# A graph-attention kernel: last strips, tail and order of the strip loop rearranged together

**Profiler page.** The page is one execution under the profiler, slowest core; times in us unless marked ns, Lnnn a source line. Parts: engine busy times, 40 slices in busy tenths (PEclk is TensorE's granted clock), DMA queues, the critical chain, the costliest instruction groups (busy, mean ns, idle before and its releaser), DMA issues.

```text
span 924.6 us, 14987 instructions
## 1 busy us (share of the span) xinstructions
PE 713.4 (77%) x5007; PEld 577.6 (62%) x5007; DVE 788.5 (85%) x790; ACT 696.0 (75%) x1187; POOL 286.9 (31%) x164
## 2 busy tenths in 40 slices
PE   1507687988978888988988887987988987769883
PEld 1506476777766766776766766766776766644431
DVE  3886789989999999989999999999989996535885
ACT  0498667977977977967977977977976977746883
POOL 1000202242132242231342242242242232125885
PEclk8657979999999999999999999999999999988997
DMA  9999999999999999999999999999999997927222
GB/s 246 329 374 394 373 350 372 351 359 371 350 368 371 372 371 371 365 349 370 373 371 370 372 371 371 371 371 371 371 371 372 358 274 207 253 41 189 58 58 58
DMA packets 224101, 294.93 MB, mean 319 GB/s; under 512 B 4545, under 2 KB 218049, under 8 KB 224065
## 3 DMA queue, kind: packets, MB, share of 16 engines
q1 hardware_dynamic: 214848, 290.27, 91.7%
q0 software_dynamic: 9216, 4.20, 3.8%
HBM read 281.80 MB, written 12.65 MB: 318 GB/s over the span
## 4 chain that ended last, share of the span: by engine, by line
PE 40%; issue 16%; ACT 14%; DVE 11%; DMA 8%; POOL 5%; SPq 4%; ACTq 0%; POOLq 0%; DVEq 0%
PE ps L450 31%; ACT ps L534 13%; PE ps L418 7%; DMA arena<-in_adj 5%; DVE arena L622 5%; POOL arena L404 4%; DMA sums<-arena 3%; DVE ps L627 3%; SPq L347 3%; DVE arena L605 1%; PE ps L437 1%; SPq L332 1%; POOL arena L408 1%; PE ps L425 1%; DVE arena L626 1%
## 5 line engine op out<-in xcount | busy, mean ns | idle before, releaser
L534 ACT ACTIVATE ps<-ps,arena 128x1024 f32<-128x1024 f32 x512 | 555.9, 1086 | 180.7 <-DVE arena L626 111.0
L450 PE MATMUL ps<-ident,arena 128*128 128x128 f32 x4096 | 559.8, 284 | 75.9 <-ACT ps L534 57.8
L450 PEld LDWEIGHTS ps<-ident,arena 128*128 128x128 f32 x4096 | 463.0, 145 | 162.2 <-ACT ps L534 138.8
L605 DVE TENSOR_TENSOR arena<-arena 128x3072 f32<-128x3072 f32 (+2 forms) x115 | 359.3, 3125 | 13.8 <-DMA arena<-in_adj 10.6
L391 POOL DMA_INDIRECT sums<-arena x64 | 175.3, 2738 | 530.1 <-DVE arena L661 230.8
L418 PE MATMUL ps<-ident,arena 128*128 128x128 f32 x512 | 75.0, 295 | 104.5 <-DVE ps L627 61.8
L418 PEld LDWEIGHTS ps<-ident,arena 128*128 128x128 f32 x512 | 62.4, 152 | 111.4 <-issue 67.2
L622 DVE TENSOR_REDUCE arena<-ps 128x1 f32<-128x1024 f32 x64 | 78.3, 1224 | 44.4 <-PE ps L418 42.7
L534 ACT ACTIVATION_READ_ACCUMULATOR ps<-ps,arena 128x1 f32 x512 | 100.4, 196 | 0.0
L601 DVE TENSOR_TENSOR arena<-arena 128x3072 f32<-128x3072 f32 (+2 forms) x23 | 71.8, 3123 | 14.6 <-DMA arena<-in_adj 14.6
L627 DVE SCALAR_TENSOR_TENSOR ps<-ps,arena 128x1024 f32<-128x1024 f32 x64 | 82.1, 1282 | 0.3 <-issue 0.3
(11 more groups left out here) (76 smaller groups left out, 202.3 us busy)
## 6 DMA issues: line engine op xcount, KB each, us to landing
arena<-in_adj SPq DMA_DIRECT2D x160, 1536.0 KB, 14.9
arena<-in_adj SPq DMA_DIRECT2D x16, 512.0 KB, 7.1
arena<-in_adj SPq DMA_DIRECT2D x8, 1024.0 KB, 11.1
sums<-arena SPq DMA_DIRECT2D x1, 4160.0 KB, 22.3
arena<-sums SPq DMA_DIRECT2D x8, 512.0 KB, 7.2
out<-arena SPq DMA_DIRECT2D x16, 256.0 KB, 2.3
sums<-arena POOLq DMA_INDIRECT x64, 8.4
w_sb<-in_L_gnn_W SPq DMA_DIRECT2D x1, 256.0 KB, 2.7
```

What stands on the lines that cost most here:

```text
L450: mm = pe.transpose(turned_ps[n % 2][:, m, :], piece(i, r, nq)[:, m, q * P:(q + 1) * P], ident[:, :])
L534: act.activation(turned_ps[n % 2], turned_ps[n % 2], ACT.Exp, scale=KAPPA, bias=cert[:, i, q, G:G + 1], accum_out=cert[:, i, q, r:r + 1]). ...
L605: dve.tensor_tensor(acc_of(nq), acc_of(nq), piece(i, r, nq), ALU.max).then_inc(f_acc, 1)
```

**Old kernel.**

| what | value |
|---|---|
| median of 3 runs | 926.92 us (926.0 to 927.3) |
| profiled execution: its time, its span | 926.4 us, 924.6 us |
| TensorE / VectorE / ScalarE / GpSimd busy | 713.4 / 788.5 / 696.0 / 286.9 us |
| mean granted TensorE clock | 0.933 |
| HBM read, written | 281.80 MB, 12.65 MB |

**Reference program.**

```python
# x: 8192 x 128, W: 4 x 128 x 128
h = relu(layernorm(x))
proj = einsum('nf,hfo->hno', h, W)
scores = leaky_relu(s_src[:, :, None] + s_tgt[:, None, :])   # 4 x 8192 x 8192
attn = softmax(adj[None] + scores, axis=1)
vals = elu(einsum('hij,hjo->hio', attn, proj) + h[None])
out = x + vals.mean(axis=0)
```

**Modification.** Seven things are rearranged. (1) The last strip's pieces go into the unused two thirds of the slots of the strip before it, with semaphores of their own. (2) The loads of x for the output are issued between the reads of the sums instead of ahead of the last scatters. (3) The index work of the last strips is placed at earlier chunks. (4) The tail's banks are opened sooner, the check moves to another bank, and 15 transposes without a use run before the first sums are turned. (5) `EARLY` becomes 0, so that the first maxima of a strip are turned ahead of its first chunks; in one place they are turned ahead of the last chunk of the strip before. (6) The order of the first nine chunks of a wide strip changes (`FRONT`). (7) The first set of a wide strip's first two pieces is compared while the last column maximum of the strip before is being turned (`first_set_max`), and the second running maximum moves ahead of `find_same`.

```diff
+    FRONT = [(0, 0), (1, 0), (2, 0), (0, 1), (1, 1), (0, 2), (2, 1), (1, 2), (2, 2)]
-    check_ps = c["psum"][1][:, 512:1024]
+    check_ps = c["psum"][3][:, 512:1024]
...
+        if last_strip(g, i):
+            return ring[:, slot(former_of(g, i)[1], r), RT * (WIDE - P):RT * WIDE].rearrange("p (t j) -> p t j", t=RT)
...
+        if nq == NQ:
+            return FRONT + [(r, q) for r in range(LEAD, G) for q in range(nq)]
...
-    IDX_AT = {1: 2, 2: 5, 3: 8}
-    SUM_AT = {1: 3, 2: 8, 3: 13}
-    COPY_AT = {1: 4, 2: 9, 3: 15}
-    EARLY = 2
+    IDX_AT = {1: 1, 2: 2, 3: 8}
+    SUM_AT = {1: 2, 2: 4, 3: 13}
+    COPY_AT = {1: 2, 2: 5, 3: 15}
+    SOON = {STRIPS - 3: (6, 9, 10)}
+    NEXT_AT = {STRIPS - 3: NQ * G - 1, STRIPS - 2: 13}
+    EARLY = 0
+    WARM = 15
... sync
+                    if last_strip(g, i):
+                        sp.dma_start(piece(g, i, r), adj_r[r, :, :, cols]).then_inc(f_end[r], 16)
+                        continue
...
-            for k in range(RING - LAST_SLOT):
-                sp.dma_start(x_rows[k], x_t[:, k * XT:(k + 1) * XT, :]).then_inc(t_x, 16)
             sp.wait_ge(f_added, NT * 16)
             for k in range(G):
                 sp.dma_start(agg[:, k * RT:(k + 1) * RT, :], sums_t[:, k * RT:(k + 1) * RT, :]).then_inc(t_agg[k], 16)
+                if k % 2 == 1:
+                    sp.dma_start(x_rows[k // 2], x_t[:, k // 2 * XT:(k // 2 + 1) * XT, :]).then_inc(t_x[k // 2], 16)
... tensor, strip
-                turn_maxima(g, i, 0)
+                if not known(g) or Q not in [S + 1 for S in NEXT_AT]:
+                    turn_maxima(g, i, 0)
...
+                    if known(g) and Q in NEXT_AT and n == NEXT_AT[Q]:
+                        turn_maxima(*latter_of(g, i), 0)
... tensor, tail
+            pe.wait_ge(f_added, NT * 16)
+            for n in range(WARM):
+                pe.transpose(agg_ps[0][:, n % QUAD * P:(n % QUAD + 1) * P], ident[:, :], ident[:, :])
+            turn_sums(0)
             pe.wait_ge(g_d, CHECKS)
-            open_banks(1)
-            pe.wait_ge(f_rows, STRIPS)
-            turn_sums(0)
             turn_sums(1)
... vector, strip
+                    if q == nq - 1 and not last_strip(g, i) and split(*after):
+                        first_set_max(*after)
                     column_max(g, i, q)
...
                     piece_max(*after, 1)
+                    if not soon:
+                        piece_max(*after, 2)
                 if not first_strip(g, i):
                     find_same(*before)
... vector, tail
-            fill(2)
-            dve.wait_ge(t_x, 16 * (RING - LAST_SLOT))
```

More of the change, by code:

```diff
@@ L202, in peaked_path @@
     f_in = [sem(f"slot{n}_landed") for n in range(RING)]
+    f_end = [sem(f"last_strip{r}_landed") for r in range(G)]
     f_turn = sem("chunk_turned")
@@ L207, in peaked_path @@
     f_acc = sem("pieces_max")
+    f_acc0 = sem("first_set_of_two_pieces_max")
     f_max = sem("substrip_max")
@@ L227, in peaked_path @@
     t_stage = sem("tail_sums_staged")
-    t_x = sem("tail_x_landed")
+    t_x = [sem(f"tail_x{k}_landed") for k in range(RING - LAST_SLOT)]
     t_part = sem("tail_quarters_ready")
@@ L264, in subs, with split @@
         return WIDTHS[number(g, i)] if known(g) else NQ
+    def split(g, i):
+        return subs(g, i) == NQ and (not known(g) or number(g, i) >= 2)
     def sets_to(g, i):
@@ L285, in landed, with wait_landed, piece @@
         return g * (16 * BODY * G // RING) + 16 * ((i * G + r) // RING + 1)
-    def piece(i, r, nq):
+    def wait_landed(engine, g, i, r):
+        if last_strip(g, i):
+            engine.wait_ge(f_end[r], 16)
+        else:
+            engine.wait_ge(f_in[slot(i, r)], landed(g, i, r))
+    def piece(g, i, r):
+        nq = subs(g, i)
+        if last_strip(g, i):
+            return ring[:, slot(former_of(g, i)[1], r), RT * (WIDE - P):RT * WIDE].rearrange("p (t j) -> p t j", t=RT)
         return ring[:, slot(i, r), 0:RT * nq * P].rearrange("p (t j) -> p t j", t=RT)
@@ L316, in added_before, with index_at @@
             engine.wait_ge(f_added, sets_to(*former_of(g, i)) * 16)
-    IDX_AT = {1: 2, 2: 5, 3: 8}
-    SUM_AT = {1: 3, 2: 8, 3: 13}
-    COPY_AT = {1: 4, 2: 9, 3: 15}
-    EARLY = 2
+    def index_at(g, i):
+        if known(g) and number(g, i) in SOON:
+            return SOON[number(g, i)]
+        nq = subs(g, i)
+        return IDX_AT[nq], SUM_AT[nq], COPY_AT[nq]
+    IDX_AT = {1: 1, 2: 2, 3: 8}
[4 more added lines that the diff above has]
+    EARLY = 0
     CHECKS = 20
+    WARM = 15
     with nc.Block() as block:
@@ L340, in strip @@
                 for r in range(G):
+                    cols = bass.ds(sets_to(g, i) * P, nq * P)
+                    if last_strip(g, i):
+                        sp.dma_start(piece(g, i, r), adj_r[r, :, :, cols]).then_inc(f_end[r], 16)
+                        continue
                     if not (known(g) and Q * G + r < RING):
@@ L345, in strip @@
                         sp.wait_ge(s_stat, 1)
-                    cols = bass.ds(sets_to(g, i) * P, nq * P)
-                    sp.dma_start(piece(i, r, nq), adj_r[r, :, :, cols]).then_inc(f_in[slot(i, r)], 16)
+                    sp.dma_start(piece(g, i, r), adj_r[r, :, :, cols]).then_inc(f_in[slot(i, r)], 16)
                 if known(g) and Q == 0:
@@ L382, in former @@
                 nq, Q = subs(g, i), number(g, i)
-                pool.wait_ge(f_exp, at(g, i, nq * G) + 2)
-                pool.tensor_copy(hist[:, bass.ds(sets_to(g, i), nq), :], cert[:, i, 0:nq, :]).then_inc(f_kept, 1)
+                if not last_strip(g, i):
+                    pool.wait_ge(f_exp, at(g, i, nq * G) + 2)
+                    pool.tensor_copy(hist[:, bass.ds(sets_to(g, i), nq), :], cert[:, i, 0:nq, :]).then_inc(f_kept, 1)
                 pool.wait_ge(f_rows, Q + 1)
@@ L447, in turn_chunk @@
                 if q == 0:
-                    pe.wait_ge(f_in[slot(i, r)], landed(g, i, r))
+                    wait_landed(pe, g, i, r)
                 for m in range(RT):
-                    mm = pe.transpose(turned_ps[n % 2][:, m, :], piece(i, r, nq)[:, m, q * P:(q + 1) * P], ident[:, :])
+                    mm = pe.transpose(turned_ps[n % 2][:, m, :], piece(g, i, r)[:, m, q * P:(q + 1) * P], ident[:, :])
                 mm.then_inc(f_turn, 1)
             def strip(g, i):
-                nq = subs(g, i)
-                turn_maxima(g, i, 0)
+                nq, Q = subs(g, i), number(g, i)
+                if not known(g) or Q not in [S + 1 for S in NEXT_AT]:
+                    turn_maxima(g, i, 0)
                 for n in range(EARLY, nq * G):
@@ L460, in strip @@
                     if not first_strip(g, i):
-                        if n == IDX_AT[nq]:
+                        if n == index_at(g, i)[0]:
                             turn_idx(*former_of(g, i))
-                        if n == SUM_AT[nq]:
+                        if n == index_at(g, i)[1]:
                             sum_same(*former_of(g, i))
+                    if known(g) and Q in NEXT_AT and n == NEXT_AT[Q]:
+                        turn_maxima(*latter_of(g, i), 0)
                 if not last_strip(g, i):
@@ L500, in _ @@
             strips_of(pe, strip)
+            pe.wait_ge(f_up, NT)
+            open_banks(2)
             turn_idx((STRIPS - 1) // BODY, (STRIPS - 1) % BODY)
@@ L504, in _ @@
             pe.wait_ge(f_exp, NT * G + 2)
+            open_banks(0)
+            open_banks(1)
+            pe.wait_ge(f_rows, STRIPS)
             pe.wait_ge(g_d, 1)
             pe.matmul(check_ps[:, 0:2 * H], ones[:, :], wsq[:, :], start=True, stop=True).then_inc(g_n, 1)
-            pe.wait_ge(f_up, NT)
-            open_banks(0)
-            open_banks(2)
             pe.wait_ge(g_d, CHECKS - 2)
             pe.transpose(check_ps[0:1, 0:P], bad[:, 0:1], ident[:, :]).then_inc(g_b, 1)
+            pe.wait_ge(f_added, NT * 16)
+            for n in range(WARM):
+                pe.transpose(agg_ps[0][:, n % QUAD * P:(n % QUAD + 1) * P], ident[:, :], ident[:, :])
+            turn_sums(0)
             pe.wait_ge(g_d, CHECKS)
-            open_banks(1)
-            pe.wait_ge(f_rows, STRIPS)
-            turn_sums(0)
             turn_sums(1)
@@ L535, in strip @@
                                    accum_out=cert[:, i, q, r:r + 1]).then_inc(f_exp, 1)
-                    if not first_strip(g, i) and n == COPY_AT[nq]:
+                    if not first_strip(g, i) and n == index_at(g, i)[2]:
                         copy_sum(*former_of(g, i))
@@ L563, in fill @@
             def fill(w):
-                act.wait_ge(t_open, 1 if w % 3 == 0 else 3)
+                act.wait_ge(t_open, 2 + w % 3)
                 if w >= 3:
@@ L587, in _ @@
                 k = w * 2 // QUAD + 2
+                if (w + 2) % 3 != 2 and 3 <= w + 2 < PAIRS:
+                    fill(w + 2)
                 if w % 2 == 1 and k < NT // QUAD:
                     stage_sums(k)
-                if (w + 2) % 3 != 2 and 3 <= w + 2 < PAIRS:
```

(52 more changed lines are left out.)

**Outcome.** The edit saved 2.3% of the run time.

The changed kernel takes 904.81 us (median of 4 runs, 904.16 to 905.15), against 926.46 us before in the same session: a ratio of 0.9773, with a 95% interval of 0.9746 to 0.9799. The profiled execution has a span of 903.2 us, 21.4 us shorter. VectorE is busy for 788.6 us as before, ScalarE for 696.2 us; TensorE's busy time falls from 713.4 to 689.4 us, though it has 15 more instructions, and its mean granted clock (the share of full speed that its clock was given) rises from 0.933 to 0.964.

A forecast was written before the change was run, and what follows sets the result against it. The prediction took VectorE to bound the wide strips at 33.1 us each, and the last scatters and GpSimd's pace the end. Gains of 22 + 13 + 1, or 36 us, gave 891 us, range 880 to 911 us.

The forecast's parts named there:

- VectorE decides: Wide strips: with ScalarE's loop at about 32 us, VectorE sets 33.1 us a strip, about 22 us less over 19 strips.
- main doubt: Wide strips: whether the loads can follow the shorter strip, at 382 GB/s.
- ScalarE's wait for the first bias: Each wide strip: turning the maxima first should cut ScalarE's standstill from 3.7 us to about 1.3 us.
- The slower way that the forecast feared: Wide strips: earlier third bias and no early chunks make ScalarE wait anew, 35.1 us a strip, about 929 us; slower 0.06.
- 7 us from the moved loads: Six last scatters: moving loads of x and the last strip away from the first two saves 7 us.
- 6 us from earlier starts: Kernel's end: earlier indices and the last strip's early load start the scatters sooner, worth 6 us.
- 1 us from the projections: Tail: transposes without a use shorten the first projections by 1 to 2 us, counted as 1 us.
- 22 + 13 + 1: Whole kernel: wide strips 22 us, last scatters 13 us, first projections 1 us; 36 us less, 891 us.

The follow-up runs named there:

- the ends alone: Changed kernel with the old order of the wide strips put back, narrow strips keeping `EARLY` at 0, ends staying changed: 912.44 us against 926.82 us, ratio 0.9856.
- the middle alone: Kernel before with `FRONT`, `EARLY = 0` in all strips, `first_set_max` and the second running maximum sooner, ends as before: 914.09 us, ratio 0.9867.

**Why the prediction was right in its time and wrong in the middle.**

The forecast was 891 us, with a range of 880 to 911 us; the kernel takes 904.8 us, down from 926.5. The direction and the end were right, the gain of the wide strips was put down to the wrong thing. That the time fell into the range is in part luck: with the ends alone changed the kernel took 912.4 us, above the range, and what brought it below 911 us was, as far as the runs show, TensorE's clock, for which the forecast had no term.

- **Main cause.** Two things bring the 21.7 us. The end of the kernel is shorter: with the ends alone changed it took 912.4 us, 14.4 us less. And the wide strips (384 columns of `adj` each) hardly ever run at a low TensorE clock any more, 1 of 18 instead of 8: the last of them begins 8.0 us sooner. The steady strip itself became no shorter: its loads hold it at 34.4 us.
- **"VectorE decides: 33.1 us a strip, 1.2 us less, over 19 strips about 22 us."** This step failed. The strip takes 34.40 us after and 34.2 us before, both at full clock. The transfers run at 371 GB/s in all, and a strip's 12.6 MB of `adj` with some 0.2 MB of scatters last 34.4 us at that rate; VectorE, which had not waited for `adj` in mid-kernel, now does so in every strip. With a third of the loads left out the changed kernel took 886.8 us, 18 us less, at 33.48 us a strip, while the old order with the same light loads stayed at 926.8 us. So the new order did lower the engines' own limit, by 0.7 us and not 1.2, and the loads stood just above it. The 0.4 us between 33.1 and 33.48 us is a reading of the forecast: it took VectorE's share of a stretch whose strips last 34.7 us on the mean for one of 34.3 us and so found 32.2 us of work in a strip, where each strip has 32.6 us. The forecast named the loads as its main doubt, a needed rate of 382 GB/s against 369 seen, and added the 22 us all the same. The Trainium skill, page "DMA: Bandwidth & Descriptors", section "Where 436 GB/s comes from", says that the memory side, about 358 GB/s per core, binds transfers between HBM and SBUF; the measured 371 GB/s is a little above it, and the measurement decides.
- **What the forecast left out: the clock.** Its own row for the middle shows a mean clock of 0.98, and it made no term of it. In the kernel before, 8 of 18 wide strips had a granted clock under 1.00 (0.85 to 0.95) and took 35.2 to 36.8 us instead of 34.26 us, 12.0 us in all; after, one strip has it. In the old order TensorE stood still for 2.93 us in one piece in each strip. With 14 transposes without a use in that stop, and nothing else changed, the old kernel took 919.0 us, 6.8 us less, its last wide strip began 6.5 us sooner, and one of 18 strips was below full clock. That this stop led to the low clock is thus shown for the old order; why it did so in 8 strips and not in the other 10 is open. That the new order keeps the clock for the same reason (its steady stops of TensorE are at most 1.8 us) is read from its trace and wasn't tried apart. The 12.0 us shrink to 8.0 us because the loads now hold the strips at 34.4 us, some 0.2 us more in each of 18. The Trainium skill, page "TensorE: Matmul & The Clock Gate", section "Part 1: The HAM clock gate (the "warmup" mystery)", states that the low clock is the default and that activity lifts it; the trace agrees, as 17 of the 18 strips with the filled stop ran at 1.00.
- **ScalarE's wait for the first bias, to fall from 3.7 to about 1.3 us a strip.** It did not fall in sum: 27.8 us over seven strips for 26.0 us, in 12 pieces instead of 7. With a third of the loads left out it was still 21.2 us, in a strip looked at closely two pieces of 1.98 and 1.54 us: the third set's bias, needed a chunk sooner, is the second. The slower way that the forecast feared was there as a wait, and no cost of it shows: with the light loads VectorE was busy for 97.5% of a strip, ScalarE for 84%.
- **The end: 7 us from the moved loads, 6 us from earlier starts, 1 us from the projections.** The sum of 14 us fits the 14.4 us measured, and the stretches of the changed kernel are near: the scatters take 6.8 us less, their start comes 5.1 us sooner behind the last wide strip, the rest is 1.4 us shorter. But these terms don't stand apart. With the loads of x moved and nothing else the kernel took 923.5 us, 2.3 us less: the first scatter became short, the second stayed at 5.1 us, and the fourth then waited 5.78 us for its row indices. The projections' gain fits the clock, 0.71 from 830 to 845 us before and 1.00 from 810 to 830 us after, behind 15 extra transposes; it wasn't isolated.
- **Sum.** 22 + 13 + 1 was forecast, 8.0 + 11.9 + 1.4 came in the trace. The order of the middle alone gained 12.7 us and the ends alone 14.4 us; these add up to 27.1 us and gave 21.7 us together, in the main since both turn the maxima of the two narrow strips ahead of their chunks: the way from the last wide strip to the first scatter became 5.3 us shorter with the ends alone, 3.6 us with the middle alone and 5.1 us with both. That accounts for 3.8 of the 5.4 us; this one order of the narrow strips wasn't tried apart.

**What to carry to other kernels.**

When an edit shortens the loop of the busiest engine, work out the rate that the loads then need and compare it with the best rate the trace shows in that stretch; a copy of the kernel with lighter loads tells which of two close limits holds. Split a loop's mean period by granted clock before pricing it: a few long rounds at a low clock can be worth more than the waits in the others, and here filling TensorE's longest stop brought most of it back. In a serial tail, a term taken from one link is worth only what the next link's own readiness allows.

**What was not expected of the hardware.**

The granted clock fell in strips in which TensorE was busy most of the time (30.05 of 35.24 us in one at 0.95). A stop of 2.93 us in one piece stood in each strip, and the clock fell in 8 of 18; with the stop cut to 1.4 us it fell in one. In the tail it stood at 0.56 from 830 to 840 us, behind a stop of 4.74 us. And the stream of `adj` in pieces of 1,536 bytes, with the scatters beside it, held 371 GB/s in nearly every strip at full clock of the kernels with full loads, and 383 GB/s from 70 to 115 us, where GpSimd was busy for only 4.0 us.
